# Weights of the experts loaded behind the states and wo, the norm's Newton steps ahead of the low parts, and 16 warm-up products in place of 14

## The chip, the cores and the metric

The kernel runs on all 8 cores of one Trainium2 chip. Each core computes one row of the batch and none talks to another. The time is the device time of the slowest core in microseconds (us).

## What is computed

One block on x of shape (8, 1024, 128) in f32: a layer norm, then `x + attention(xn) + experts(xn)`.

```python
xn = _layernorm(x, axis=-1)
q = silu(xn @ Wq.T); k = silu(xn @ Wk.T); v = xn @ Wv.T        # 16 heads of 64
lr, wd = sigmoid(xn @ Wlr.T) * 0.001, sigmoid(xn @ Wbeta.T) * 0.9
def step(carry, xs):                                          # over 16 chunks of 64 tokens
    p_q = softmax(einsum('bnhd,bDhd->bnhD', qi, W_in), axis=1)
    o = einsum('bnhD,bDhd->bnhd', p_q, W_out)
    p = softmax(einsum('bnhd,bDhd->bnhD', ki, W_in), axis=1)
    grad_out = einsum('bnhD,bnhd->bDhd', -p, vi)
    a = einsum('bDhd,bnhd->bnhD', W_out, vi)
    s = sum(p * a, axis=-1, keepdims=True)
    grad_in = einsum('bnhd,bnhD->bDhd', ki, -(p * a - p * s))
    W_in  = wi * W_in  - li * grad_in
    W_out = wo * W_out - lo * grad_out
x = x + o @ Wo.T + sum over 8 experts of gate_e * (relu(xn @ W1_e + b1_e) @ W2_e + b2_e)
```

The gate of a token keeps the most probable experts until their probabilities sum to 0.8.

## The kernel before

The program of each engine is written out by hand, with semaphores between them. The 1024 tokens of a core are cut into 16 chunks of 64, four chunks to a step of 256 tokens. A unit is one chunk of one quad (4 heads), so there are 64 units, and the main loop has one slot for each. In a slot TensorE does the products of the attention unit and beside them a fixed share of the projections of the next step and of the experts' products (`ups_at`, `ys_at`, `proj_at`).

Products that need more than one pass of the fast f32 format are done with both operands split: the high part `hi` is the value rounded (ScalarE, `split_hi` L453), the low part `lo` is what is left (`value - hi`, VectorE L907 or GpSimd L389), and `mm3` makes three products of 256 columns from them: hi·hi, hi·lo, lo·hi. There are 14 weights to split, each 128 x 512: wq, wk, wv in two halves (n = 0 to 5) and w1 of the eight experts (n = 6 to 13). In the profile's names `wq_hi`, `wq_lo` and so on are those parts, and `xnT_hi`, `xnT_lo` those of the normed and transposed input. A weight is loaded into one of ten landing places (eight in the second half of `qkT`, two in `raw_ring`).

Around the change the work is this:

- **SyncE** (L338 to L369) issues on its queue the first half of x, the six halves of wq, wk, wv, then four of w1, then (once two zero fills are done) w2 (2 MB), b2, the second half of x, and the last four of w1, each of which waits until a landing place is free.
- **ScalarE** first issues on its own queue: `front_s` (the identity and small tables), the states in three transfers (L444: 64 rows of 4 KB; L446 twice: 64 partitions with 8 pieces of 256 B, so 1024 pieces in all), `wo_s` (512 KB) and `row_s`. Then, strictly in this order: high parts of wq, wk, wv; `hi_xnT(0)` and `hi_xnT(1)` (L458); the wait for the states and their scaling (L533); the tanh of head pairs 0 and 1 (L498); two copies of xnT; `split_hi(3)` (second half of wq); tanh of pair 2; `split_hi(4)` (second half of wk); and then the slots.
- **VectorE** makes the layer norm of the first 512 tokens in links 0 to 8: statistics, variance, and after link 3 GpSimd computes a first guess of 1/sqrt with `pow` (L383). Links 4 to 7 are one Newton step on it (L890 to L896), link 8 is `xn` (L902). Between links 3 and 4 VectorE makes `VECTOR_SPLITS` low parts.
- **GpSimd** makes the other low parts. The first of them waits for the whole of `xn` (`xn_ready` 2).
- **TensorE** first does warm-up products on zeros (`b_zm<-ez`, 128x256 f32; each shows as two rows in the profile), `WARM_UP[0]` of them, then transposes two tiles of xn (L616), then does `WARM_UP[1]` more, transposes the other two tiles, and projects q and k of pairs 0, 1 and 2. Pair 0 waits for xnT's parts and for the low parts of wq and wk. Pair 2 waits for VectorE's silu of pair 0 (L984), because it writes the same bank. Then the slots begin. Slot 0 starts with products on `wo_s` and the states.

Three waits decide when the first head pair goes through:

```python
for n in range(3): split_hi(n)
hi_xnT(0)
hi_xnT(1)
eng.wait_ge(state_load, 16 * 3)
eng.activation(w_in, w_in, ACT.Copy, scale=W_IN_SCALE)
for pair in range(FIRST_PAIRS - 1): tanh_qk(0, pair)
```

Of the kernel before, what the change touches and what calls it, by code (L numbers as in the profile page):

```python
# [19 lines left out]
def build(nc, x, wqT, wkT, wvT, w1, w2, b2, front_pack, row_pack, state_pack, woT, out):  # L20
# [3 lines left out]
    PAIRS = HD // P  # L24
    QUADS = PAIRS // 2
    E, _, F = w1.shape
    FT = F // P
    CHUNKS = L // CHUNK
# [16 lines left out]
    with ctx:  # L45
# [6 lines left out]
        def sem(name):  # L52
            return ctx.enter_context(nc.semaphore(name))
# [98 lines left out]
        state_load = sem("state_load")  # L152
        wo_load = sem("wo_load")
# [7 lines left out]
        lo_rest_ready = sem("lo_rest_ready")  # L161
# [61 lines left out]
        LANDED, RING = land.shape[1], raw_ring.shape[1]  # L223

        def raw(n):
            return land[:, n] if n < LANDED else raw_ring[:, (n - LANDED) % RING]
# [2 lines left out]
                 for w, parts in ((wqT, wq_s), (wkT, wk_s), (wvT, wv_s))]  # L229
        SPLIT += [(w1[e], [t[:, e] for t in w1_s]) for e in range(E)]  # L230
        QKV_SPLITS = 6
        VECTOR_SPLITS = 2


        W_IN_SCALE, QK_SCALE = 0.5, 2.0


        WARM_UP = 13, 1
        FIRST_PAIRS = 3
        FFN_SLOT = 3  # L240
        PROJ_SLOT = 3
# [93 lines left out]
        def qk_bank(step, pair):  # L335
            return b_up if step == 0 and pair % 2 else b_proj
# [3 lines left out]
        @block.sync  # L340
        def _(eng):
            def load_x(g):
                eng.dma_start(res[:, g * GT:(g + 1) * GT],
                              x[g * GTOK:(g + 1) * GTOK].rearrange("(t p) d -> p t d", p=P)).then_inc(x_load[g], 16)

            def load_weights(n):

                if n >= LANDED + RING:
                    eng.wait_ge(lo_rest_ready, n - RING - VECTOR_SPLITS + 1)
                eng.dma_start(raw(n), SPLIT[n][0]).then_inc(split_load[n], 16)  # L350

            load_x(0)
            for n in range(QKV_SPLITS):
                load_weights(n)
            for n in range(6, LANDED + RING):
                load_weights(n)
            eng.wait_ge(zeros_set, 1)
            for dst, src in ((w2_s[:], w2.rearrange("e (t f) d -> f e t d", f=P)), (b2_s[0:E], b2)):
                eng.dma_start(dst, src).then_inc(out_load, 16)
            load_x(1)  # L360
            for n in range(LANDED + RING, len(SPLIT)):
                load_weights(n)


            for tile in range(TILES):
                step, t = divmod(tile, 2)
                eng.wait_ge(y_used, (step + 1) * 2 * E - 1 + t)
                eng.wait_ge(attn_added, tile + 1)
                eng.dma_start(out[tile * P:(tile + 1) * P], res[:, tile]).then_inc(out_stored, 16)  # L369
            eng.wait_ge(out_stored, 16 * TILES)  # L370

        @block.gpsimd
        def _(eng):
# [11 lines left out]
            def split_lo(n):  # L385

                _, parts = SPLIT[n]
                eng.wait_ge(hi_ready, n + 1)
                eng.tensor_tensor(parts[1], raw(n), parts[0].bitcast(F32), ALU.subtract)\  # L389
                    .then_inc(lo_rest_ready, 1)  # L390
# [15 lines left out]
            eng.wait_ge(xn_ready, 2)  # L406
            for n in range(VECTOR_SPLITS, QKV_SPLITS - 1):
                split_lo(n)

            for slot in range(SLOTS):  # L410
                if learns(r := slot - 1):

                    step, c, k, _, _ = unit_of(r)
                    bs = slice(2 * k, 2 * k + 2)
                    if c == 0 and k == 0 and step % 2 == 0:
                        eng.wait_ge(rates_ready, step // 2 + 1)
                    eng.wait_ge(a_mm, r + 1)
                    eng.tensor_tensor(states[:, 0:2, bs], states[:, 0:2, bs],  # L418
                                      wd_s[:, :, bs, step * SC + c].unsqueeze(3).broadcast_to([P, 2, 2, CHUNK]),
                                      ALU.mult).then_inc(decayed, 1)  # L420
                if live(r := slot):

                    eng.wait_ge(erec_ready, r + 1)

                    if r >= 2 * QUADS:
                        eng.wait_ge(attn_mm, attended(r))
                    eng.tensor_tensor(pz[:, r // QUADS % 2, r % QUADS], ez[:, r % 2], erec[:, r % 2].unsqueeze(2).broadcast_to([P, 4, CHUNK]),  # L427
                                      ALU.mult).then_inc(p_ready, 1)
                if slot in POOL_GATES_SLOT:
                    for n in POOL_GATE_LINKS:  # L430
                        gates(POOL_GATES_SLOT.index(slot), n)
                if slot == 0:
                    split_lo(QKV_SPLITS - 1)
                if 1 <= slot <= E:
                    split_lo(QKV_SPLITS + slot - 1)
                if slot == GUESS_SLOT:
                    guess_rstd(1)
# [163 lines left out]
        def _(eng):  # L601
# [3 lines left out]
            def mm3(o, a, b, cols):  # L605
                mm(o, a[0], b[0][:, cols], stop=False)
                mm(o, a[0], b[1][:, cols], start=False, stop=False)
                return mm(o, a[1], b[0][:, cols], start=False)
# [43 lines left out]
            def project_qk(step, pair):  # L652
                n = step * PAIRS + pair
                c = slice(pair * P, (pair + 1) * P)
                tok = slice(step * TOK, (step + 1) * TOK)
                if pair == 0:
                    eng.wait_ge(xnT_ready, min(step, 2) + 1)
                if step == 0 and pair == 0:
                    eng.wait_ge(lo_first_ready, VECTOR_SPLITS)
                if step == 0 and pair == PAIRS // 2:  # L660
                    eng.wait_ge(lo_rest_ready, 5 - VECTOR_SPLITS)

                if step == 0 and pair >= 2:
                    eng.wait_ge(qk_ready, n - 1)
                if step:
                    eng.wait_ge(qk_ready, n)
                    if n > PAIRS:
                        eng.wait_ge(vT_ready, n - PAIRS)
                o = qk_bank(step, pair)
                mm3(o[:, 0:TOK], [w[:, c] for w in wq_s], xnT_s, tok)  # L670
                mm3(o[:, TOK:2 * TOK], [w[:, c] for w in wk_s], xnT_s, tok).then_inc(qk_mm, 1)
# [5 lines left out]
            def project_first_v(quad):  # L677
                if quad % 2 == 0:
                    eng.wait_ge(lo_rest_ready, (6 if quad else 3) - VECTOR_SPLITS)

# [11 lines left out]
            def up(i):  # L692
                step, e, half = ffn_of(i)
                if step == 0 and half == 0:
                    eng.wait_ge(lo_rest_ready, QKV_SPLITS - VECTOR_SPLITS + e + 1)

# [54 lines left out]
            eng.wait_ge(warm_set, 1)  # L751
            for part, count in enumerate(WARM_UP):
                for _ in range(count):
# [4 lines left out]
            for pair in range(FIRST_PAIRS):  # L758
                project_qk(0, pair)

            for slot in range(SLOTS):
# [62 lines left out]
                for pair in first_pairs_at(slot)[:1]:  # L824
                    project_qk(0, pair)
# [8 lines left out]
                for pair in first_pairs_at(slot)[1:]:  # L834
                    project_qk(0, pair)
# [30 lines left out]
        def _(eng):  # L866
# [39 lines left out]
            def lo_part(lo, full, hi):  # L906
                return eng.tensor_tensor(lo, full, hi.bitcast(F32), ALU.subtract)  # L907
# [6 lines left out]
            def split_lo(n):  # L914
                _, parts = SPLIT[n]
                eng.wait_ge(hi_ready, n + 1)
                lo_part(parts[1], raw(n), parts[0]).then_inc(lo_first_ready, 1)
# [100 lines left out]

            for n in range(LN_LINKS + 1):
                layernorm(0, n)  # L1020
                if n == 3:
                    for i in range(VECTOR_SPLITS):
                        split_lo(i)
            for part in range(2):
                split_xnT(part)
            for pair in range(FIRST_PAIRS - 1):
# [122 lines left out]
```

## Time and profile before

| what | us |
|---|---|
| median of 3 runs (two near each other, one disturbed) | 280.23 (279.77 to 316.43) |
| the profiled execution | 278.22 |
| its span on the slowest core, 5 | 276.4 |
| spans of the eight cores | 274.3 to 276.4 |
| PE busy of the span | 263.9 |
| DVE, ACT, POOL busy | 180.9, 198.9, 99.6 |

PE is TensorE, PEld its weight loads, DVE VectorE, ACT ScalarE, POOL GpSimd, SP SyncE; a q behind a name is that engine's instruction queue, where DMAs are issued. Times in rows count from the start of the span, and unless a core is named they are those of core 5. In rows of a timeline the first number is the start, the second the duration, and in brackets stands how long the engine sat idle before and what released it. What the profiled execution has beyond its span (278.22 against 276.4) lies outside the first and last instruction. The mean granted clock of TensorE is 0.994 of full speed on every core.

### The profile page before, as it was taken

What the parts mean: (1) busy time and instruction counts of PE and PEld (TensorE: products, weight loads), DVE (VectorE), ACT (ScalarE), POOL (GpSimd) and SP (SyncE); (2) the same over time, 40 slices, a digit from 0 to 9 for tenths busy, and PEclk for the clock granted to TensorE, in tenths of its full rate; (3) what the DMA queues carried; (4) which work ended last, traced back from release to release, by engine and by line L of the source; (5) the groups of instructions that cost most, each with busy time, mean ns of one, the idle gap of its engine ahead of it and who ended that gap; (6) DMA issues with size and microseconds to landing.
All of it is one profiled execution on the core that took longest, in us unless ns stands there. A gap on an engine that the chain in (4) does not pass through costs nothing.

```text
span 276.4 us, 11142 instructions; the slowest of 8 cores (274.3 to 276.4 us)
## 1 busy us (share of the span) xinstructions
PE 263.9 (95%) x4188; PEld 241.9 (88%) x4188; DVE 180.9 (65%) x787; ACT 198.9 (72%) x862; POOL 99.6 (36%) x152
## 2 busy tenths in 40 slices
PE   8589588999999999999999999999999999999996
PEld 6468588899999989999999989999999999999995
DVE  2445878668767868665777667667766667667522
ACT  1378797887767778766877777677767777677771
POOL 2233568553531333222263223322333234224110
PEclk9979999999999999999999999999999999999999
DMA  6997002200000000000000000000000000000000
GB/s 122 291 320 217 5 9 75 73 4 4 4 2 2 5 2 21 0 6 4 0 5 4 0 4 21 2 4 2 4 2 4 2 2 24 4 2 2 4 2 20
DMA packets 6837, 8.82 MB, mean 32 GB/s; under 512 B 1528, under 2 KB 3776, under 8 KB 6784
## 3 DMA queue, kind: packets, MB, share of 16 engines
q1 hardware_dynamic: 5280, 6.82, 8.9%
q10 hardware_dynamic: 1504, 1.29, 1.7%
q8 instruction: 34, 0.56, 0.8%
q14 instruction: 19, 0.16, 0.2%
HBM read 7.59 MB, written 0.52 MB: 29 GB/s over the span
## 4 chain that ended last, share of the span: by engine, by line
PE 87%; DMA 5%; ACT 4%; DVE 2%; issue 1%; ACTq 1%; DVEq 0%
PE b_exp L603 21%; PE b_up L603 15%; PE b_zm L603 14%; PE b_proj L603 12%; PE b_y L603 8%; PE b_ag L603 7%; PE b_ag L819 5%; DMA states<-in_state_pack 5%; PE b_ag L823 2%; PE b_ag L820 2%; ACT ez L525 2%; DVE qkT L984 1%; DVE nmax L1033 0%; ACT tanh_s L498 0%; PE b_exp L649 0%
## 5 line engine op out<-in xcount | busy, mean ns | idle before, releaser
L525 ACT ACTIVATE ez<-b_zm,nmax 128x64 f32<-128x64 f32 x256 | 78.7, 318 | 46.5 <-DVE nmax L1033 46.4
L427 POOL TENSOR_TENSOR pz<-ez,erec 128x256 f32<-128x256 f32 x64 | 39.6, 618 | 121.8 <-DVE erec L1078 121.6
L603 PE MATMUL b_exp<-w_s,hbuf 128*128 128x128 f32 x504 | 66.9, 275 | 0.3 <-issue 0.3
L603 PEld LDWEIGHTS b_exp<-w_s,hbuf 128*128 128x128 f32 x504 | 61.6, 191 | 0.8 <-issue 0.6
L525 ACT ACTIVATION_READ_ACCUMULATOR ez<-b_zm,nmax 128x1 f32 x256 | 53.3, 208 | 0.0
L1033 DVE TENSOR_REDUCE nmax<-b_zm 128x4 f32<-128x256 f32 x64 | 27.1, 424 | 39.6 <-PE b_zm L603 39.3
L519 ACT ACTIVATE hbuf<-b_up,front_s 128x256 f32<-128x256 f32 x112 | 48.9, 512 | 0.7 <-PE b_up L603 0.7
L418 POOL TENSOR_TENSOR states<-states,rates 128x256 f32<-128x256 f32 x60 | 37.4, 624 | 27.3 <-PE b_ag L603 25.2
L1048 DVE TENSOR_TENSOR kv<-b_ag,rates 128x256 f32<-128x256 f32 x60 | 25.5, 425 | 17.9 <-PE b_ag L820 15.6
L603 PE MATMUL b_up<-xnT_hi,w_hi 128*128 128x256 f32 x112 | 32.5, 290 | 0.0
L603 PE MATMUL b_zm<-wo_s,states 64*64 64x128 f32 x512 | 28.7, 294 | 3.9 <-DVE qkT L984 3.0
L603 PE MATMUL b_up<-xnT_hi,w_lo 128*128 128x256 f32 x112 | 31.5, 281 | 0.0
L603 PE MATMUL b_up<-xnT_lo,w_hi 128*128 128x256 f32 x112 | 31.4, 280 | 0.0
L1055 DVE CUSTOM_DVE_ANT_0 pa_tok<-b_ag,p_tok 128x64 f32<-128x64 f32 x120 | 22.2, 222 | 11.6 <-ACT p_tok L556 11.5
L1072 DVE SCALAR_TENSOR_TENSOR g_tok<-b_ag,s_tok,p_tok 128x64 f32<-128x64 f32 x120 | 28.2, 277 | 0.0
L564 ACT ACTIVATE out_map<-b_zm 128x256 f32<-128x256 f32 x64 | 25.8, 403 | 0.0
L603 PE MATMUL b_zm<-qkT,states 64*64 64x128 f32 x512 | 25.8, 269 | 0.0
L1067 DVE TENSOR_TENSOR states<-states,b_ag 128x256 f32<-128x256 f32 x60 | 25.0, 416 | 0.0
L556 ACT ACTIVATE p_tok<-b_ag 128x128 f32<-128x128 f32 x60 | 16.7, 278 | 10.9 <-PE b_ag L823 10.9
L603 PEld LDWEIGHTS b_zm<-wo_s,states 64*64 64x64 f32 x512 | 13.6, 131 | 11.8 <-DVE qkT L984 3.4
L999 DVE SCALAR_TENSOR_TENSOR res<-b_exp,gate,res 128x128 f32<-128x128 f32 x63 | 21.6, 343 | 3.0 <-PE b_exp L603 2.9
L984 DVE SCALAR_TENSOR_TENSOR qkT<-tanh_s,b_proj 128x512 f32<-128x512 f32 x28 | 19.2, 685 | 6.4 <-ACT tanh_s L498 6.4
(154 smaller groups left out, 617.9 us busy)
## 6 DMA issues: line engine op xcount, KB each, us to landing
raw_ring<-in_w SPq DMA_DIRECT2D x6, 256.0 KB, 2.8
res<-in_x SPq DMA_DIRECT2D x2, 256.0 KB, 4.1
qkT<-in_wqT SPq DMA_DIRECT2D x2, 256.0 KB, 7.9
qkT<-in_wkT SPq DMA_DIRECT2D x2, 256.0 KB, 8.7
qkT<-in_wvT SPq DMA_DIRECT2D x2, 256.0 KB, 9.1
wo_s<-in_woT ACTq DMA_DIRECT2D x1, 512.0 KB, 14.6
qkT<-in_w SPq DMA_DIRECT2D x2, 256.0 KB, 10.8
out<-res SPq DMA_DIRECT2D x8, 64.0 KB, 1.6
```

Source lines behind the costliest of these rows:

```text
L418: eng.tensor_tensor(states[:, 0:2, bs], states[:, 0:2, bs], wd_s[:, :, bs, step * SC + c].unsqueeze(3).broadcast_to([P, 2, 2, CHUNK]), ALU ...
L427: eng.tensor_tensor(pz[:, r // QUADS % 2, r % QUADS], ez[:, r % 2], erec[:, r % 2].unsqueeze(2).broadcast_to([P, 4, CHUNK]), ALU.mult).the ...
L519: op = eng.activation(hbuf[:, e % 2, ft], up_bank(i)[:, n * TOK:(n + 1) * TOK], ACT.Relu, bias=b1_s[:, e * FT + ft:e * FT + ft + 1])
L525: return eng.activation(ez[:, r % 2, n], z_ps[:, n % 2, n // 2], ACT.Exp, bias=nmax[:, r % 2, n:n + 1], accum_out=esum[:, r % 2, n:n + 1])
L564: eng.activation(out_map[:, odd, 2 * k:2 * k + 2], map_ps, ACT.Copy).then_inc(map_ready, 1)
L603: return eng.matmul(o, a, b, start=start, stop=stop, **kw)
L984: eng.scalar_tensor_tensor(qkT[:, step % 2, pair // 2, :, :, pair % 2], tanh_s[:, n % 2].rearrange(split, a=2, c=SC), 1.0, qk_bank(step, p ...
L1033: eng.tensor_reduce(nmax[:, r % 2].rearrange("p (a b) -> p b a", b=2), z_ps, AX.X, ALU.max, negate=True)\
L1048: eng.tensor_tensor(kv[:, r % 2].rearrange("p a s d -> p (a s) d"), kv_ps.rearrange("p (a d) -> p a d", d=CHUNK), lr_s[:, k, :, step * SC ...
L1055: op = eng.tensor_tensor_reduce(out=pa_tok[:, h], in0=a_ps[:, h], in1=p_tok[:, r % 2, h], scale=1.0, scalar=0.0, op0=ALU.mult, op1=ALU.add ...
L1067: eng.tensor_tensor(blocks, blocks, grad_ps.rearrange("p h i d -> p i h d"), ALU.add).then_inc(state_ready, 1)
L1072: op = eng.scalar_tensor_tensor(g_tok[:, r % 2, h], a_ps[:, h], s_tok[:, r % 2, h:h + 1], p_tok[:, r % 2, h], ALU.subtract, ALU.mult)
```

## The change

SyncE issues x and three weights, then waits until all three transfers of the states have landed; it issues the other three halves of wq, wk, wv, and then waits until `wo_s` has landed before it issues any w1. VectorE makes one low part in place of two, and makes it after `xn`, so that the Newton links and `xn` follow link 3 with only the guess between them. GpSimd makes the low part of wk as its first, still after `xn_ready` 2. TensorE waits for it before pair 0 by a wait of its own; the counts of the other waits follow `VECTOR_SPLITS`. The warm-up is 14 products ahead of the first transposes and 2 between the transposes, against 13 and 1.

```diff
-        VECTOR_SPLITS = 2
+        VECTOR_SPLITS = 1
...
-        WARM_UP = 13, 1
+        WARM_UP = 14, 2
...
             load_x(0)
-            for n in range(QKV_SPLITS):
+            for n in range(3):
                 load_weights(n)
-            for n in range(6, LANDED + RING):
+            eng.wait_ge(state_load, 16 * 3)
+            for n in range(3, QKV_SPLITS):
+                load_weights(n)
+            eng.wait_ge(wo_load, 16)
+            for n in range(QKV_SPLITS, LANDED + RING):
                 load_weights(n)
...
                 if step == 0 and pair == 0:
                     eng.wait_ge(lo_first_ready, VECTOR_SPLITS)
+                    eng.wait_ge(lo_rest_ready, 2 - VECTOR_SPLITS)
...
             for n in range(LN_LINKS + 1):
                 layernorm(0, n)
-                if n == 3:
-                    for i in range(VECTOR_SPLITS):
-                        split_lo(i)
+            for i in range(VECTOR_SPLITS):
+                split_lo(i)
```

VectorE at the end of the norm's first half, before (link 3 is the row on top; `newton` and `rstd` are the Newton step, `xn` the normed input):

```order
L887 TENSOR_TENSOR var_eps<-var_eps,spread 128x4
L907 TENSOR_TENSOR wq_lo<-qkT,wq_hi 128x512
L907 TENSOR_TENSOR wk_lo<-qkT,wk_hi 128x512
L890 TENSOR_TENSOR newton<-rstd 128x4
L892 TENSOR_TENSOR newton<-newton,var_eps 128x4
L894 TENSOR_SCALAR newton<-newton 128x4
L896 TENSOR_TENSOR rstd<-rstd,newton 128x4
L902 TENSOR_SCALAR xn<-res,mean,rstd 128x128 x4
L907 TENSOR_TENSOR xnT_lo<-b_y,xnT_hi 128x256
```

and the same place in the changed kernel:

```order
L892 TENSOR_TENSOR var_eps<-var_eps,spread 128x4
L895 TENSOR_TENSOR newton<-rstd 128x4
L897 TENSOR_TENSOR newton<-newton,var_eps 128x4
L899 TENSOR_SCALAR newton<-newton 128x4
L901 TENSOR_TENSOR rstd<-rstd,newton 128x4
L907 TENSOR_SCALAR xn<-res,mean,rstd 128x128 x4
L912 TENSOR_TENSOR wq_lo<-qkT,wq_hi 128x512
L912 TENSOR_TENSOR xnT_lo<-b_y,xnT_hi 128x256
```

Both low parts have left the place ahead of the Newton step; that of wq stands behind `xn` now, and that of wk is gone from VectorE.

SyncE's first issues in the changed kernel, from x to w2 (`state_load` and `wo_load` are the semaphores of the states' and wo's transfers, `qkT<-in_w` and `raw_ring<-in_w` are w1):

```order
L343 DMA res<-in_x 128x4x128
L350 DMA qkT<-in_wqT 128x512
L350 DMA qkT<-in_wkT 128x512
L350 DMA qkT<-in_wvT 128x512
L350 DMA qkT<-in_wqT 128x512 [waits state_load]
L350 DMA qkT<-in_wkT 128x512
L350 DMA qkT<-in_wvT 128x512
L350 DMA qkT<-in_w 128x512 [waits wo_load]
L350 DMA qkT<-in_w 128x512
L350 DMA raw_ring<-in_w 128x512 x2
L363 DMA w_s<-in_w 128x32x128 [waits zeros_set]
```

No issue has changed its place in the queue; the two waits are new, and before all of these rows up to `raw_ring` stood without a wait.

GpSimd after the guess, in the changed kernel:

```order
L387 TENSOR_TENSOR rstd<-var_eps,minus_half 128x4
L393 TENSOR_TENSOR wk_lo<-qkT,wk_hi 128x512
L393 TENSOR_TENSOR wv_lo<-qkT,wv_hi 128x512
L393 TENSOR_TENSOR wq_lo<-qkT,wq_hi 128x512
L393 TENSOR_TENSOR wk_lo<-qkT,wk_hi 128x512
L431 TENSOR_TENSOR pz<-ez,erec 128x256
```

The first `wk_lo` is the row that VectorE had; the rest stood in this order before.

## Rows read from the trace of the kernel before

**Rows 1.** The page: busy time by engine, and TensorE's clock in 40 slices.

```profile
PE 263.9 (95%) x4188; PEld 241.9 (88%) x4188; DVE 180.9 (65%) x787; ACT 198.9 (72%) x862; POOL 99.6 (36%) x152
PEclk9979999999999999999999999999999999999999
```

**Rows 2.** The chain that ended last, 0 to 60 us: start, us, what.

```profile
2.42 13.25 DMA states<-in_state_pack
15.69 0.63 ACT states L533
17.58 0.98 PE b_proj L603 x6
```

**Rows 3.** Timeline of ACT: start, us, instruction, idle before and releaser.

```profile
9.80 0.63 ACT L453 ACTIVATE wk_hi<-qkT 128x512 fp32r<-128x512 f32 x1 [1.32 <-DMA qkT<-in_wkT]
10.95 0.63 ACT L453 ACTIVATE wv_hi<-qkT 128x512 fp32r<-128x512 f32 x1 [0.52 <-DMA qkT<-in_wvT]
13.05 0.39 ACT L458 ACTIVATE xnT_hi<-b_y 128x256 fp32r<-128x256 f32 x1 [1.47 <-PE b_y L616]
...
16.23 0.58 ACT L498 ACTIVATE tanh_s<-b_proj 128x512 f32<-128x512 f32 x1
...
17.90 0.65 ACT L453 ACTIVATE wq_hi<-qkT 128x512 fp32r<-128x512 f32 x1
...
19.09 0.63 ACT L453 ACTIVATE wk_hi<-qkT 128x512 fp32r<-128x512 f32 x1
```

**Rows 4.** Timeline of DVE, from the low parts to the first part of xnT.

```profile
10.46 0.69 DVE L907 TENSOR_TENSOR wk_lo<-qkT,wk_hi 128x512 fp32r<-128x512 f32 x1 [1.26 <-ACT wk_hi L453]
11.07 0.15 DVE L890 TENSOR_TENSOR newton<-rstd 128x4 f32<-128x4 f32 x1
...
11.86 1.11 DVE L902 TENSOR_SCALAR xn<-res,mean,rstd 128x128 f32<-128x128 f32 x4
13.47 0.42 DVE L907 TENSOR_TENSOR xnT_lo<-b_y,xnT_hi 128x256 fp32r<-128x256 f32 x1 [0.50 <-ACT xnT_hi L458]
```

**Rows 5.** Timeline of POOL: the guess and low parts.

```profile
6.90 1.02 POOL L383 TENSOR_TENSOR rstd<-var_eps,minus_half 128x4 f32<-128x4 f32 x1 [4.79 <-DVE var_eps L887]
13.05 1.27 POOL L389 TENSOR_TENSOR wv_lo<-qkT,wv_hi 128x512 fp32r<-128x512 f32 x1 [5.12 <-DVE xn L902]
...
19.86 1.27 POOL L389 TENSOR_TENSOR wk_lo<-qkT,wk_hi 128x512 fp32r<-128x512 f32 x1
```

**Rows 6.** Timeline of PE: warm-up, pair 0 (first and last), slot 0, pair 4.

```profile
4.25 5.73 PE L603 MATMUL b_zm<-ez 128*128 128x256 f32 x19
...
13.95 0.54 PE L603 MATMUL b_proj<-xnT_hi,wq_hi 128*128 128x256 f32 x1 [0.28 <-DVE xnT_lo L907]
...
15.14 0.41 PE L603 MATMUL b_proj<-xnT_hi,wk_lo 128*128 128x256 f32 x1
...
18.49 0.45 PE L603 MATMUL b_zm<-wo_s,states 64*64 64x128 f32 x8
...
21.80 0.28 PE L603 MATMUL b_proj<-xnT_hi,wq_hi 128*128 128x256 f32 x1
```

**Rows 7.** Busy time in a stretch: PE, PEld, DVE, ACT, POOL; clock, DMA share, GB/s.

```profile
14.00:17.40 3.40, 2.84 (x12) 2.54 (x12) 0.99 (x2) 1.73 (x5) 0.32 (x1) 0.50 1.02 336
```

**Rows 8.** DMA, 8.5 to 11 us: ACT's queue (packets, MB, share of 16 engines).

```profile
q10 hardware_dynamic: 579, 0.14, 30.2%
```

**Rows 9.** DMA, 11 to 15 us, and then 18 to 24 us: all packets.

```profile
DMA packets 980, 1.35 MB, mean 338 GB/s; under 512 B 454, under 2 KB 460, under 8 KB 980
...
DMA packets 853, 1.73 MB, mean 289 GB/s; under 512 B 6, under 2 KB 6, under 8 KB 853
```

**Rows 10.** DMA issues by line, 0 to 60 us: size, median us to landing.

```profile
raw_ring<-in_w SPq DMA_DIRECT2D x6, 256.0 KB, 2.8
...
qkT<-in_wkT SPq DMA_DIRECT2D x2, 256.0 KB, 8.7
```

**Rows 11.** Timeline of ACT on core 0: high part of wv, tanh of pair 0.

```profile
10.52 0.63 ACT L453 ACTIVATE wv_hi<-qkT 128x512 fp32r<-128x512 f32 x1 [1.11 <-DMA qkT<-in_wvT]
...
15.27 0.58 ACT L498 ACTIVATE tanh_s<-b_proj 128x512 f32<-128x512 f32 x1
```

## The prediction

> **What bounds the kernel now.** I read the page first. TensorE is busy 263.9 of 276.4 us, and its clock is full except in two early slices [rows 1]. So nearly everything behind the start is TensorE's own work in a fixed order, which this change doesn't touch: a gain or a loss can only come from the first 20 us, and the rest moves as a block. The 12.5 us in which TensorE is not busy are mostly waits in the first 40 us.
>
> The chain of waits comes next. Its first long piece is the states' transfer, 13.25 us up to 15.67, followed by their scaling on ACT [rows 2]. The reader is to see there that ACT, an engine that takes its work strictly in order, holds back the tanh of pair 0 until 16.23 [rows 3], though the product that it reads was made from 13.95 on [rows 6]. Behind it the chain runs through DVE's silu to pair 2 on PE at 17.58 and slot 0 at 18.49 [rows 2, 6].
>
> The timelines show a second chain just under it, that of xn. The guess of 1/sqrt is there at 6.90 + 1.02 = 7.92 [rows 5], but DVE goes on with the Newton step only at 11.07, as it first waits for the high part of wk and makes its low part [rows 4]; xn starts at 11.86 and ends at 12.97. PE has no work from the end of its warm-up, 4.25 + 5.73 = 9.98, to 12.6 [rows 6], and from 14.0 to 17.4 its granted clock is 0.50, so 1.2 GHz in place of 2.4 [rows 7].
>
> **The change part by part.**
>
> *Newton ahead.* Four links take 11.86 - 11.07 = 0.79 and xn 1.11 [rows 4]. From 7.95 they end at 9.85, so 3.1 us are freed on DVE. They don't arrive whole. ACT makes the high part of wv before that of xnT, and wv lands for it at 10.95, whose row ends at 11.58, with the next row of ACT starting about 0.1 before that [rows 3]. So `xnT_hi` starts at 11.5 in place of 13.05. From its start to pair 0 on PE before it was 13.95 - 13.05 = 0.90 [rows 3, 6]. Pair 0 then starts at 12.4, a gain of 1.55. What is late next is thus the landing of wv, a transfer that the change leaves where it was.
>
> *Low parts moved.* DVE's of wq (0.69, as that of wk took [rows 4]) now runs from 9.85 to 10.55, hidden under ACT's wait for wv; without that cover it would delay `xnT_lo` by at most 0.69. POOL's of wk starts when the high part is made, 9.80 + 0.63 [rows 3], and takes 1.27 [rows 5]: done at 11.7, 0.7 before pair 0. That of wv follows, done at 13.0 in place of 14.3. Both cost nothing. If wk landed 0.7 later, POOL would be late, where DVE's 0.69 would not.
>
> *Longer warm-up.* 19 rows in 5.73 us are 0.30 each [rows 6], two rows to a product, so a product is 0.4 to 0.9 by its clock and I take 0.45 at the high clock that they have at the end. The first transposes then start at 9.98 + 0.45 = 10.4, two more products end at 11.4 and the second pair of transposes at 11.7. ACT wants the first at 11.5 and the second at 11.9: hidden. Were wv early, this would cost up to 0.8. PE's gap ahead of pair 0 shrinks from 2.6 us to 0.7. So I take the clock as full: the six products of a pair take 0.98 [rows 2], not the 15.14 + 0.41 - 13.95 = 1.60 of before [rows 6]. Bounds of the term: 0 (clock as before) to 0.62 on pair 0.
>
> *States ahead of weights.* The trace of before doesn't show ACT's queue alone, so I bound it. From 8.5 to 11 us it moved 579 packets, nearly all the 256 B pieces of the states, in 30.2% of 16 engines over 2.5 us, which is 20.9 ns each [rows 8]. At 11 us some 454 small ones are left [rows 9], and by then x and three weights have landed (wv 10.95 [rows 3]), so nothing of SP competes any more. Alone they take 454 x 20.9 / 16 ns = 0.6 us if the engines fill up, and about 4 as in the stretch of before if they gain nothing. ACT started about 0.7 behind the last small packets (15.0 to 15.69). The states are there at 12.3 at best and at 15.7 at worst. I take 12.6, nearer to the packets' own time since the engines were full in those stretches (338 GB/s [rows 9]) and two thirds of them were SP's. Then the scaling of the states runs from 12.6 to 13.2, the product of pair 0 is there at 12.4 + 0.98 = 13.4, and the tanh starts at 13.4 in place of 16.23: 2.8 us earlier. PE is late last, by 0.2.
>
> The Trainium skill speaks against this step. Its page "DMA: Bandwidth & Descriptors", section "Specifications", says that transfers below 512 B are not at line rate because the engine must read, modify and write. By that rule the 256 B pieces are slow by themselves and taking SP's weights away frees little; the states would stay near 15.7 and the gain near 0. The 20.9 ns of a piece [rows 8] (12 GB/s for an engine, against 338 / 16 = 21 with large ones [rows 9]) agree that small pieces are slower per byte, but not slow enough to fill the 4 us. It is the second rival below.
>
> *Weights behind the states.* This is the added wait, and it has a price. SP sees the states at 12.6 and issues the second wq and wk at 12.6 and 13.1. Queued behind SP's wait are all of these, w1, w2, b2 and the second x. To landing it takes 2.8 with free queues and 8.7 in the crowd of before [rows 10]. I take 2.8, as only wo (512 KB, 1.5 to 1.8 us at 338 to 289 GB/s [rows 9]) is under way, and 0.9 for each that follows (256 KB at 289 GB/s). wq is there at 15.4, wk at 16.3, wv at 17.2. ACT wants the first at 17.90 - 2.8 = 15.1 and the second at 19.09 - 2.8 = 16.3 [rows 3]. That is 0.3 late and on time. Who waits for it: pair 2's tanh on ACT, and by way of POOL's `wk_lo`, ended at 21.13, PE's pair 4 at 21.80 [rows 5, 6], so 0.6 of slack. I count 0.2; the bounds are 0 and, with 8.7 to landing, 22 - 16.3 - 0.6 = 5.
>
> *w1 behind wo.* wo goes right behind the states, from 12 to 13.8, and is seen at 14.5; slot 0 wants it at 18.49 - 2.8 = 15.7 [rows 6]. The w1 follow the second wv without a gap. w2 and the second x end some 2 us later than before, near 29, and are first needed past 35. All of it costs 0, and were wo slow it would cost slot 0 its lateness.
>
> **Sum.** On core 5 it is 2.8 - 0.2 = 2.6. Core 0 sets a smaller one: wv_hi at 10.52 puts the tanh at 10.52 + 0.55 + 0.90 + 0.98 = 12.95 against 15.27 [rows 11], 2.3. The slowest core may be another afterwards, so I take 2.5. The profiled execution, 278.22 (span 276.4), becomes 275.7 (273.9). The median shown, 280.23, is 2.0 above the profiled execution, and less 2.5 it is 277.7: the forecast. That is 0.9%, within the 2% that a measurement of this kernel can tell from no change.
>
> **The rivals.**
>
> *The clock stays low.* PE's stretch from 10 to 14 us still has a gap and light work. If 1.2 GHz comes again for 3.4 us [rows 7], pair 0 takes 0.6 more and what follows, now without cover from the states, about as much again and a little: 1.5 in all. Gain 1.0, time 279.2. For it: the clock fell the last time after such a stretch. Against: the gap was 2.6 and would be 0.7.
>
> *The pieces are slow by themselves, and the held weights come late.* States at 15.7 as before, so Newton's gain stays hidden behind them; SP issues the second wq at 15.7 and the second wk at 16.2, which land at 18.5 and 19.4 or later, against 17.90 and 19.09 wanted. It decides from a wk landing past 19.09 + 0.6. Price 0.3 to 0.9 with 2.8 to landing, more in a crowd: time 280.8, slower than before.
>
> *The held weights eat half.* The states come at 12.6 but wo's large packets keep the second wq to some 5 us to landing, 17.6. That is 2.5 late, less 0.6 of slack: gain 0.9, time 279.3.
>
> *More is freed.* With fewer transfers in flight wk and wv land sooner too, by up to 1 us, and the whole start follows: gain 3.5, time 276.7.
>
> **How the numbers follow.** The forecast has 0.58, the clock 0.12, the slow pieces 0.08, half eaten 0.12, more freed 0.10. The range that takes in the forecast's bounds, the clock and half eaten is 276.0 to 280.0; the slow pieces lie above. Faster by over 2% would need 5.6 us, more than the sum of everything freed: 0.02. Slower by over 2% needs the far bound of the held weights: 0.02. Within 2%: 0.96.
>
> **What would show it.** In the changed profile: xn starts near 8.8; ACT's wait for the states is under 0.5 us and no longer the longest piece of the chain; the states land near 12.6; pair 0 starts near 12.4 at clock 1.00 and no slice is at 0.50 behind 10 us; slot 0 starts near 15.7; ACT waits 0 to 0.5 for the second wq. The forecast is wrong if the states land past 14, if ACT waits over 1 us for the second wq or wk, or if slot 0 starts earlier by 2.5 us and the span doesn't follow.

## The result, and the profile after

The changed kernel takes 278.33 us against 280.45 for the kernel before (medians of 16 runs each). The ratio is 0.9936 with a 95% interval of 0.9912 to 0.9961, so it is 1.8 us faster (1.1 to 2.5). That ratio, like every ratio and mean below, leaves out the executions in which one die took over 1% longer than the other at a lower clock, or the time lay over 1.5% above the fastest of the same kernel. The forecast was 277.7, a gain of 2.5. The two profiled executions alone would mislead: 278.22 before and 279.21 after. The time is that of the slowest of eight cores, and in these two executions the cores have drawn apart. The spans of the changed kernel:

```profile
core 2: 273.3 us, clock 1.000
core 3: 276.9 us, clock 0.988
...
core 6: 277.4 us, clock 0.994
core 7: 273.8 us, clock 1.000
```

Before, they lay within 2.1 us of each other, all at clock 0.994. Now four cores end at 273.3 to 273.8, two at 275.2 and 275.3, and two at 276.9 and 277.4. Over all runs the slowest core lies 2.2 us above the mean one now, and lay about 2.0 above it in the runs of the kernel before beside the experiments, so the wide spread belongs to this pair of executions more than to the change. It still serves for the question what the late cores lose. The chain that ended last on core 6, in its first 60 us, has two transfers where it had one [rows 2]:

```profile
2.43 10.18 DMA states<-in_state_pack
13.00 6.17 DMA qkT<-in_wkT
```

The transfer of the states takes 10.18 us here and took 13.25 on core 5 before, and the second wk has stepped into the chain. The rows of before are those of core 5, whose states came last of all eight; a table below compares each core with itself. The same on ACT, core 6, to be laid beside [rows 3]:

```profile
11.33 0.63 ACT L457 ACTIVATE wv_hi<-qkT 128x512 fp32r<-128x512 f32 x1 [0.95 <-DMA qkT<-in_wvT]
12.63 0.63 ACT L537 ACTIVATE states<-states 128x512 f32<-128x512 f32 x1
13.74 0.60 ACT L502 ACTIVATE tanh_s<-b_proj 128x512 f32<-128x512 f32 x1 [0.48 <-PE b_proj L607]
...
15.47 0.63 ACT L457 ACTIVATE wq_hi<-qkT 128x512 fp32r<-128x512 f32 x1
16.12 0.60 ACT L502 ACTIVATE tanh_s<-b_proj 128x512 f32<-128x512 f32 x1
19.19 0.63 ACT L457 ACTIVATE wk_hi<-qkT 128x512 fp32r<-128x512 f32 x1 [2.47 <-DMA qkT<-in_wkT]
```

and on core 2, where nothing waits for it:

```profile
16.26 0.62 ACT L457 ACTIVATE wk_hi<-qkT 128x512 fp32r<-128x512 f32 x1
```

The tanh of pair 0 starts at 13.74 with PE as its last releaser, no longer the states. Then ACT stands 2.47 us for the second wk. On cores 0, 1 and 3 it stands 1.1 to 2.0. DVE and PE of core 6 show how much of what is won at slot 0 is left a little later [rows 4, 6]:

```profile
7.52 0.16 DVE L895 TENSOR_TENSOR newton<-rstd 128x4 f32<-128x4 f32 x1 [1.21 <-POOL rstd L387]
...
8.31 1.12 DVE L907 TENSOR_SCALAR xn<-res,mean,rstd 128x128 f32<-128x128 f32 x4
```

```profile
12.74 0.39 PE L607 MATMUL b_proj<-xnT_hi,wq_hi 128*128 128x256 f32 x1 [1.38 <-DVE xnT_lo L912]
...
16.02 0.45 PE L607 MATMUL b_zm<-wo_s,states 64*64 64x128 f32 x8
...
21.21 0.38 PE L607 MATMUL b_proj<-xnT_hi,wq_hi 128*128 128x256 f32 x1 [1.75 <-POOL wk_lo L393]
```

Slot 0 starts at 16.02 and pair 4 at 21.21: PE stood 1.75 us for the low part of the late wk. In the kernel before, this same core 6 started slot 0 at 16.74 and pair 4 at 21.54:

```profile
16.74 0.70 PE L603 MATMUL b_zm<-wo_s,states 64*64 64x128 f32 x8
```

So core 6 gained 0.7 us at slot 0, and not the 2.5 that lie between it and core 5 of before. Each core against itself, in the two profiled executions (us; a minus is a loss):

| core | slot 0 earlier | slot 1 earlier | span shorter | second wk, issue to landing |
|---|---|---|---|---|
| 0 | 1.0 | 0.1 | 0.0 | 5.9 |
| 1 | 0.6 | -1.1 | -1.0 | 5.9 |
| 2 | 1.7 | 1.7 | 2.0 | 3.3 |
| 3 | 1.2 | -0.7 | -2.2 | 6.3 |
| 4 | 2.2 | 2.2 | 2.2 | 3.1 |
| 5 | 3.2 | 2.8 | 3.0 | 3.8 |
| 6 | 0.7 | -0.2 | -1.4 | 6.2 |
| 7 | 1.4 | 1.4 | 1.6 | 3.5 |

Slot 0 comes 1.5 us earlier on the mean core. The four cores whose wk landed within 4 us keep that; the four with 5.9 to 6.3 have lost it, or all but 0.1, by slot 1. On cores 3 and 6 more is lost behind slot 1. This is a cost that no wait shows. Busy time by stretch on core 6 (PE, PEld, DVE, ACT, POOL, then granted clock, DMA share, GB/s):

```profile
14.00:17.00 3.00, 2.27 (x29) 1.77 (x28) 1.62 (x3) 2.63 (x6) 0.81 (x1) 1.00 0.83 139
21.00:29.00 8.00, 7.66 (x63) 6.78 (x63) 3.68 (x12) 6.00 (x24) 2.60 (x4) 0.79 0.97 286
```

From 14 to 17 the clock is 1.00, where core 5 had 0.50 before [rows 7] and core 6 itself 0.95. Behind PE's wait it falls, to 0.79 on the mean of 21 to 29, and there PE is busy 7.66 of 8 us, so each lost cycle counts. Core 3, whose wait for the low part was 1.26 us, has 0.65 in the same stretch; cores 0 and 1, with 0.40 and 1.04, keep 1.00. The transfers from 14 to 17 move 139 GB/s, against 336 in nearly the same stretch of core 5 before [rows 7]. SyncE issued the two weights a third of a microsecond apart:

```profile
12.63 0.33 SPq L350 DMA_DIRECT2D qkT<-in_wqT  x1
13.00 0.44 SPq L350 DMA_DIRECT2D qkT<-in_wkT  x1
```

```profile
qkT<-in_wqT SPq DMA_DIRECT2D x1, 256.0 KB, 2.8
...
qkT<-in_wkT SPq DMA_DIRECT2D x1, 256.0 KB, 6.2
```

The last number of the two rows just above is the time from issue to landing: the first took the 2.8 that it was given, and the second, 0.4 us behind it in the same queue, took 6.2. The engines were not idle meanwhile. From 14 to 17 on core 6 SyncE's queue alone was moving, and it kept them busy (packets, MB, share of 16 engines):

```profile
q1 hardware_dynamic: 220, 0.42, 82.7%
```

That is 0.827 x 48 / 220 = 0.18 us of an engine for a packet (16 engines over 3 us are 48).

### The profile page after: what moved, and what is told of

Read it like the earlier page. It is cut to its first block, busy times and chain, and to the rows that moved or that the text cites. A ratio compares the mean times of both kernels' runs of the same rounds, so it can differ in the third digit from the quotient of the medians.

```text
span 277.4 us, 11150 instructions; the slowest of 8 cores (273.3 to 277.4 us)
## 1 busy us (share of the span) xinstructions
PE 264.7 (95%) x4192; PEld 242.6 (87%) x4192; DVE 180.2 (65%) x786; ACT 198.9 (72%) x862; POOL 101.1 (36%) x153
## 4 chain that ended last, share of the span: by engine, by line
PE 86%; DMA 6%; ACT 4%; DVE 1%; issue 1%; ACTq 1%; SPq 0%; DVEq 0%
PE b_exp L607 21%; PE b_up L607 15%; PE b_zm L607 14%; PE b_proj L607 11%; PE b_y L607 8%; PE b_ag L607 7%; PE b_ag L824 5%; DMA states<-in_state_pack 4%; PE b_ag L828 2%; PE b_ag L825 2%; DMA qkT<-in_wkT 2%; ACT ez L529 2%; DVE qkT L989 0%; PE b_exp L653 0%; ACT tanh_s L502 0%
```

## The experiments

Each has one edit on the changed kernel, unless it says otherwise. Ratios are to the kernel before, on the same chip, with 95% intervals. The last three columns are means over the runs that count: the span of a core, the span of the slowest core, and how many of the eight cores had a mean clock under 0.997.

| kernel | ratio (interval) | core | slowest | low clock |
|---|---|---|---|---|
| the kernel before | 1 | 276.2 | 278.1 to 278.3 | 7.8 |
| the change | 0.9936 (0.9912 to 0.9961) | 274.3 | 276.5 | 1.3 |
| e1 Newton first, no holds, old warm-up | 1.0030 (1.0003 to 1.0058) | 277.0 | 279.2 | 7.0 |
| e9 Newton first, no holds, new warm-up | 1.0024 (0.9996 to 1.0053) | 277.4 | 279.1 | 6.8 |
| e2 holds alone | 0.9958 (0.9933 to 0.9983) | 275.6 | 277.0 | 7.5 |
| e5 both, old warm-up | 0.9977 (0.9945 to 1.0009) | 275.0 | 277.4 | 4.5 |
| e3 no wait for wo | 0.9921 (0.9890 to 0.9952) | 274.2 | 276.0 | 0.8 |
| e8 w1 behind the second wv | 0.9928 (0.9897 to 0.9960) | 274.1 | 275.9 | 0.6 |
| e6 all six ahead of the hold | 0.9957 (0.9928 to 0.9987) | 275.2 | 277.0 | 3.6 |
| e11 second weights behind wo too | 0.9991 (0.9947 to 1.0035) | 275.3 | 278.0 | 2.2 |
| e4 five ahead of the hold | 0.9898 (0.9857 to 0.9939) | 274.0 | 275.3 | 0.7 |
| e12 the same again | 0.9898 (0.9858 to 0.9938) | 274.1 | 275.5 | 0.5 |
| e10 four ahead of the hold | 0.9894 (0.9848 to 0.9941) | 273.6 | 275.4 | 0.5 |

### e1 and e9: the Newton step without the holds

Both undo the two waits of SyncE; e1 also has the warm-up of before.

```diff
-            for n in range(3):
-                load_weights(n)
-            eng.wait_ge(state_load, 16 * 3)
-            for n in range(3, QKV_SPLITS):
-                load_weights(n)
-            eng.wait_ge(wo_load, 16)
-            for n in range(QKV_SPLITS, LANDED + RING):
+            for n in range(QKV_SPLITS):
+                load_weights(n)
+            for n in range(6, LANDED + RING):
                 load_weights(n)
...
-        WARM_UP = 14, 2
+        WARM_UP = 13, 1
```

Expected of e1:

> No hold on SyncE and the warm-up of before; only the Newton step ahead of the low parts, with the low part of wk on GpSimd. Theory A (the held-back weights come late on some cores because SyncE's queue, once it has run dry, is slow to fill again): the second wk is never waited for by ACT; the tanh of pair 0 still waits for the states (near 15.3 to 16.2), so the gain is 0 to 0.7 us, ratio 0.998 to 1.000. Rival B (the gain of the change comes from xn alone, the holds give nothing): ratio 0.990 to 0.994, the tanh of pair 0 near 13.5.

Measured: 1.0030, slower than before by the least margin, outside both expectations. ACT, PE and the stretch behind, on core 3 of e1, the core with the longest pause:

```profile
14.96 0.63 ACT L533 ACTIVATE states<-states 128x512 f32<-128x512 f32 x1 [3.38 <-DMA states<-in_state_pack]
```

```profile
13.19 0.28 PE L603 MATMUL b_up<-xnT_hi,wk_lo 128*128 128x256 f32 x1
16.85 0.58 PE L603 MATMUL b_proj<-xnT_hi,wq_hi 128*128 128x256 f32 x1 [3.38 <-DVE qkT L985]
```

```profile
17.50:24.00 6.50, 6.50 (x37) 4.11 (x36) 2.19 (x5) 3.88 (x14) 3.17 (x3) 0.56 1.00 287
```

PE makes pairs 0 and 1 early, at full clock, and then stands 3.38 us until the states have let the tanh through. Behind that gap the clock is 0.56 for 6.5 us in which PE is busy all the time: 37 rows there, against 74 in 17.5 to 24 at clock 1.00 in the run before. In the kernel before, on core 5, the slow clock lay ahead of the states' arrival, where PE would have waited anyway [rows 7]. So the early xn with nothing else trades a slow stretch that was covered for one that is not; core 6 of the kernel before, with a pause of 1.98 us ahead of pair 2 and clock 0.80 from 17.5 to 24, was in that case already. My prediction had no term for it. The pause alone doesn't fix the clock: in the same execution core 0 has 0.74 behind 3.10 us, and core 1 keeps 1.00 behind 3.22.

The Trainium skill, page "TensorE: Matmul & The Clock Gate", section "Part 1: The HAM clock gate", says that "the default state is throttled, and activity releases the throttle". The rows agree in part: on core 3 the clock falls behind the wait, but it then stays at 0.56 over 6.5 us in which PE is busy all the time, and on core 1 it doesn't fall.

Expected of e9, written after e1:

> The changed kernel without both holds: the early Newton step and the warm-up of 14 and 2. Theory G (without the holds PE makes pairs 0 and 1 early and then stands until the states, near 14 to 15.5, and the granted clock falls behind that gap, where the products are on the path): as in the run with the early Newton step alone, clock under 1.00 in 17.5 to 24 us on 3 or more cores, ratio 0.998 to 1.004. Rival (the longer warm-up cures it): clock 1.00 on 7 or 8 cores, ratio 0.992 to 0.997.

Measured: 1.0024, 6.8 low cores; in the profiled execution seven cores have a clock under 1.00 from 17.5 to 24. Core 1 has the same gap, 3.06 us ahead of pair 2, and clock 0.54 behind it. The longer warm-up ahead of pair 0 did not help against a gap behind pair 1. Theory G holds.

### e2: the holds alone

The kernel before with the two waits of SyncE as in the change.

> The two holds on SyncE alone; norm, low parts and warm-up as before. Theory A: the states land near 12, the tanh of pair 0 starts when PE has its product (b_proj from 13.95 at the low clock, tanh near 15.5), gain on that path 0.7 us, but ACT waits 0.5 to 2 us for the second wk on some cores; ratio 0.998 to 1.004. Rival B: ratio 1.000, no wait for wk over 0.3.

Measured: 0.9958, better than I expected, with hardly a wait for wk (0.27 us on one core). The states are no longer the last releaser; PE's slow products are (core 5):

```profile
13.62 0.62 ACT L537 ACTIVATE states<-states 128x512 f32<-128x512 f32 x1
15.10 0.60 ACT L502 ACTIVATE tanh_s<-b_proj 128x512 f32<-128x512 f32 x1 [0.86 <-PE b_proj L607]
```

```profile
14.00:17.50 3.50, 3.37 (x17) 3.08 (x16) 1.36 (x3) 1.96 (x6) 0.00 (x0) 0.54 0.93 163
```

I had overlooked that with xn late, ACT asks for the second wk late too, at 18.40 on this core in place of 16.3. A late transfer costs only what it is later than its reader.

### e5: the change with the old warm-up

```diff
-        WARM_UP = 14, 2
+        WARM_UP = 13, 1
```

> The changed kernel with the warm-up of before (13 and 1 products). Theory D (the longer warm-up is what keeps the clock): PE has nothing from its last warm-up product near 10.0 to pair 0 near 12.4 but the transposes and one product, and on most cores the granted clock is 0.50 somewhere between 14 and 20 us; ratio 0.996 to 1.002. Rival (the early xn alone keeps it): the second transposes come sooner, the clock stays 1.00 there on at least 6 of 8 cores, ratio 0.991 to 0.996 as the changed kernel's.

Measured: 0.9977 with 4.5 low cores, against 0.9936 with 1.3. Theory D holds by the clocks. By the two point values the warm-up is worth about 0.4%, some 1.1 us; the intervals overlap, so that size is likely and not shown. Core 5, where x came late and PE had a gap of 1.85 us ahead of the transposes and 1.18 behind them:

```profile
11.16 0.41 PE L620 MATMUL b_y<-front_s,xn 128*128 128x128 f32 x2 [1.85 <-DVE xn L907]
...
13.40 0.55 PE L607 MATMUL b_proj<-xnT_hi,wq_hi 128*128 128x256 f32 x1 [1.18 <-DVE xnT_lo L912]
```

```profile
14.00:17.50 3.50, 3.37 (x16) 3.08 (x16) 1.22 (x2) 1.76 (x5) 0.49 (x1) 0.50 0.87 171
17.50:24.00 6.50, 6.50 (x38) 4.11 (x38) 2.73 (x7) 4.67 (x15) 3.17 (x3) 0.58 0.99 299
```

### e3, e8 and e7: why the second wk is late

e3 leaves out the wait for wo. e8 has w1 wait for the second wv in its place, so nothing is queued behind wk but wv:

```diff
-            eng.wait_ge(wo_load, 16)
+            eng.wait_ge(split_load[5], 16)
```

> The changed kernel without the wait for wo. Theory A: the wait for wo was over before SyncE came to it, so nothing moves; the second wk lands as late as in the changed kernel (ACT waits for it 1 to 2.5 us on some cores), ratio as the changed kernel's, 0.991 to 0.996. Rival C (it is the w1 transfers queued right behind that crowd out the second wk): the same lateness or more, ratio 0.995 to 1.000.

> The changed kernel, but w1 and everything behind it waits for the second wv in place of wo, so that only three transfers are queued when SyncE begins again. Rival C (the transfers queued behind crowd out wk): wk lands by 16 on every core, no wait of ACT for it, slowest core under 275, ratio 0.986 to 0.991. Theory A (the refill is slow whatever is queued behind): wk is waited for on some cores by 1 us or more, ratio 0.991 to 0.996.

Measured: 0.9921 and 0.9928, both within a step of the change. Of e3's cores three wait for the second wk, by 0.4, 0.8 and 1.0 us. On core 2 of e8 wk was issued at 12.82 and the next transfer behind wv only at 19.18, and still:

```profile
18.54 0.63 ACT L457 ACTIVATE wk_hi<-qkT 128x512 fp32r<-128x512 f32 x1 [1.58 <-DMA qkT<-in_wkT]
```

So w1 queued behind it doesn't make wk late (rival C falls), and the wait for wo neither helps nor hurts that can be seen.

e7 runs the change on core 0 alone, and hands its result out for all eight rows, so seven rows are not computed:

> The changed kernel on core 0 alone, its result handed out for all eight rows. Theory E (the dip behind the refill is the cores of the chip starting again at one time, so contention for memory): no dip, 256 KB of the second wq, wk, wv land 2.5 to 4 us from issue, packets 2 KB near 100 ns throughout. Rival F (a queue that has run dry is slow to fill by itself): the same dip, 14 to 17 us under 200 GB/s, wk 5 to 6.5 us from issue.

Measured, in its one execution:

```profile
15.96 0.63 ACT L457 ACTIVATE wk_hi<-qkT 128x512 fp32r<-128x512 f32 x1
```

```profile
14.00:17.00 3.00, 2.52 (x29) 2.09 (x30) 2.01 (x4) 2.99 (x9) 1.47 (x2) 1.00 0.77 214
```

```profile
qkT<-in_wkT SPq DMA_DIRECT2D x1, 256.0 KB, 3.2
```

wk lands 3.2 us from issue, and the stretch moves 214 GB/s. Core 0 itself had 5.9 us and 98 GB/s with all eight cores running, and 279 GB/s in the kernel before. The packets tell the two theories apart better than the rate. From 14 to 17, e7 first and then core 0 of the change:

```profile
q1 hardware_dynamic: 350, 0.64, 76.6%
```

```profile
q1 hardware_dynamic: 156, 0.29, 92.7%
```

Alone a packet takes 0.766 x 48 / 350 = 0.105 us of an engine, near the 100 ns that theory E named; with eight cores it takes 0.29, on engines that are as busy. So the dip with eight cores is slow packets, and not engines without work, which speaks for theory E, contention among the cores. What is left of the dip alone, 214 GB/s at a share of 0.77, speaks for a smaller part of theory F. It is one execution, and half of the cores of the full run had no late wk either, so neither share is shown, nor is what the cores contend for.

### e11: the dose doubled

The second wq, wk and wv wait for wo as well as for the states.

```diff
             eng.wait_ge(state_load, 16 * 3)
+            eng.wait_ge(wo_load, 16)
             for n in range(3, QKV_SPLITS):
                 load_weights(n)
-            eng.wait_ge(wo_load, 16)
```

> The changed kernel with the second wq, wk and wv held back until wo has landed too, about 1.5 to 2 us longer. Theory A: what the changed kernel loses on its late cores is the lateness of wk past its slack, so now every core waits 2 to 4 us for wq and wk together, the clock falls on some, and the slowest core is 1.5 to 4 us later than in the changed kernel; ratio 0.998 to 1.008. Rival (the spread of the cores has another cause, the lateness is covered): ratio as the changed kernel's, 0.991 to 0.996.

Measured: 0.9991, the whole gain gone by the point value; six of its twelve runs count, so the interval is wide. Of its profiled execution, at 281.65 us, only the waits are read. Even on core 1, whose clock stayed at 1.00:

```profile
15.83 0.63 ACT L457 ACTIVATE wq_hi<-qkT 128x512 fp32r<-128x512 f32 x1 [0.87 <-DMA qkT<-in_wqT]
```

All eight cores but one wait for the second wq, by 0.3 to 2.2 us. Theory A had 2 to 4 us on every core, which is too much; the direction and the ratio are as it said. Lateness past the reader is what costs.

### e6, e4, e12 and e10: how many weights ahead of the hold

The wait for the states stands behind all six halves (e6), behind five (e4, and again e12), or behind four (e10), in place of three; w1 stays behind wo. For five:

```diff
-            for n in range(3):
+            for n in range(5):
                 load_weights(n)
             eng.wait_ge(state_load, 16 * 3)
-            for n in range(3, QKV_SPLITS):
+            for n in range(5, QKV_SPLITS):
```

> The changed kernel with all six halves of wq, wk, wv issued at once and only w1 and what follows behind the waits for the states and wo. Theory A: no wait for the second wk on any core, states seen at 13.5 to 14.5, tanh of pair 0 at 14 to 15, slowest core 274 to 276, ratio 0.987 to 0.993; the dip in the transfers falls on w1. Rival (five ahead are already all that the states can bear, six push them back to where they were before): states at 15 or later, ratio 0.994 to 0.999.

> The changed kernel with the second wq and wk issued ahead of the wait for the states, so only the second wv and w1 stand behind it. Theory A: ACT waits under 0.2 us for the second wk on every core, the dip in the transfers falls on the second wv and w1, which nothing waits for; the states land later than in the changed kernel (13.5 to 14.5), which costs the tanh of pair 0 up to 1 us; slowest core 273.5 to 275.5, ratio 0.985 to 0.991. Rival B (the spread of the cores has nothing to do with the weights): ratio as the changed kernel or worse, 0.993 to 0.998.

> The changed kernel with one weight more, the second wq, ahead of the wait for the states. Theory A: the first weight of the refill is now the second wk, which lands 3 to 4 us after its issue near 12.5, so ACT waits under 0.3 us for it on nearly all cores, and the states come between those of the changed kernel and of five ahead (12.5 to 13.7); ratio 0.985 to 0.991, as good as five ahead or better. Rival: the first transfer of a refill is as late as the second was, ACT waits 1 us or more for wk on some cores, ratio 0.991 to 0.996.

> The kernel with five weights ahead of the wait once more, beside these on one chip: ratio 0.986 to 0.992, clock 1.00 on 7 or 8 cores and no wait of ACT for the second wk. If the first result was luck, 0.992 to 0.996 as the changed kernel's.

Measured: 0.9957 with six, 0.9898 twice with five, 0.9894 with four. With six the ratio is the rival's, though the states are taken up at 13.1 to 15.2 us and not at 15 or later on all cores; where they are late, e1's clock trap is back (core 4):

```profile
14.78 0.63 ACT L535 ACTIVATE states<-states 128x512 f32<-128x512 f32 x1 [3.65 <-DMA states<-in_state_pack]
```

```profile
17.50:24.00 6.50, 6.50 (x40) 4.35 (x40) 2.56 (x6) 4.19 (x14) 3.16 (x3) 0.63 0.97 252
```

With five, ACT waits 1.0 to 1.6 us for the states (0.6 to 1.6 in e12) and on no core for wk; here core 6 of e4, the same dip of the transfers, and the spans:

```profile
13.77 0.63 ACT L537 ACTIVATE states<-states 128x512 f32<-128x512 f32 x1 [1.54 <-DMA states<-in_state_pack]
...
17.16 0.62 ACT L457 ACTIVATE wk_hi<-qkT 128x512 fp32r<-128x512 f32 x1
```

```profile
14.00:17.00 3.00, 1.46 (x24) 1.19 (x22) 1.28 (x2) 2.78 (x7) 0.48 (x1) 1.00 0.64 132
```

```profile
core 2: 273.1 us, clock 1.000
...
core 7: 275.0 us, clock 1.000
```

The dip is there as in the change (132 GB/s), but it falls on transfers that nobody waits for. With four, the states come sooner than with five, and three cores wait for wk by 0.5 to 1.1 us, more than the 0.3 that I expected. The mean core is the fastest of all (273.6), the slowest like that of five.

Four or five ahead of the hold come out below both kernels: 276.8 to 277.1 us, 1.0% under before, and 0.4% under the change. Their intervals reach into that of the change, so the second is likely rather than shown; three results, of six runs each, and the narrower spread of the cores (slowest less mean 1.3 to 1.8 us, against 2.2 with the change and 2.0 before) point the same way.

## Why the prediction was right, and where it missed

- **Newton ahead.** The step ends as worked out: on core 6 the links run from 7.52, xn from 8.31, and `xnT_hi` then waits for wv, as predicted, to 11.87. Pair 0 follows 0.87 behind it, against 0.90, and the tanh 1.00 behind that, against 0.98. What was missing is that this step alone brings nothing or a small loss (e1, e9), as it moves PE's pause behind pair 1.
- **Low parts moved.** Taken to cost nothing. On cores 0, 3 and 4 GpSimd's low part of wk, begun behind xn and beside VectorE's low part of wq, took some 1.65 us in place of 1.27 and was the last that pair 0 waited for. On cores 3 and 4 that is 0.1 us; on core 0 it ended at 13.09, where `xnT_lo` was there at 12.29, so up to 0.8.
- **States ahead of weights.** Right, and for the reason given: SyncE saw them at 11.2 to 12.6, against 12.6, and as its weights ran out, ACT's queue filled the engines with the small pieces: 627 packets from 8 to 9 us on core 5, at a share of 99.7%, against 269 at 32.0% before. The rival that took the pieces to be slow by themselves would have left the states near 15.7; the measurement decides against it. The rule that it drew on, that of the Trainium skill's page "DMA: Bandwidth & Descriptors", section "Specifications", on transfers under 512 B, agrees in its direction with these rows: ACT's packets moved 0.18 MB in that microsecond, so 180 GB/s, against 338 of small and large packets together [rows 9].
- **Longer warm-up.** That it is hidden is right. Its worth was likely mis-sized: I gave the clock to the small gap and bounded the term by 0.62. By e5 it is some 1.1 us, by point values, and without it 4.5 cores fall to the low clock, against 1.3. The rival "the clock stays low" was right about the mechanism for a kernel without it.
- **Weights behind the states.** This is the step that failed in size. The first of them landed in 2.8, as taken. For the second I added 0.9 us, the rate of a full queue, and got 16.3; on core 6 it landed 6.2 us from its issue and was taken up at 19.19. Its cost was put at 0.2. PE's wait at pair 4 is 1.75 there, and on cores 3 and 6 the clock falls behind it. This is the rival "the held weights eat half" in kind. Its gain of 0.9 lies outside the measured interval (1.1 to 2.5), and its cause is not borne out: it had the second wq late, which landed in 2.6 to 3.5 on every core, and wo, which landed at 13.9 on core 6, had no packets left in the stretch of the dip.
- **w1 behind wo.** Right, no cost can be seen (e3).
- **The sum.** 2.5 us forecast, 1.8 measured; the forecast lies at the edge of the interval. I had added it up on core 5, whose states came last of all (taken up at 15.69, the other seven at 13.62 to 14.74), and on core 0. The mean core had less to win: slot 0 came 1.5 us earlier, 3.2 on core 5 and 1.0 on core 0, where 2.3 was worked out. Then the late wk took it back on four cores. Over all runs the mean core is 1.9 us shorter and the slowest 1.5 to 1.7, so most of what is missing is missing on the mean core too. The profiled execution before was a low one (278.22 against a median of 280.45) and the one after a high one (279.21 against 278.33), so this pair shows less than the runs do, and how the 1.8 splits over the terms is not shown. One term too high and one put at 0.2 that cost more: that the sum came near is in part luck.

## What to carry to other kernels

Hold a transfer back only behind as many others as its first readers leave room for: work out for each held transfer when its reader will ask for it after the gain, and allow the worst core's time from issue to landing when all cores start again at once (6.3 us here for the second of two), not the rate of a full queue. When a step makes TensorE's input early, ask where TensorE will stand next: a pause that moves from ahead of a covered stretch to ahead of a busy one can cost more in clock than the step gains. With eight cores, compare each core with itself, work out the sum for several of them and not for the one with the most to win, and look at the spread over cores and runs before explaining a difference of 1%.

## What the hardware showed that I had not expected

- When all eight cores held their weights back and issued them again at about the same time, the transfers moved 98 to 227 GB/s from 14 to 17 us by core, against 267 to 333 before, with the engines at a share of 0.78 to 1.06; one core alone moved 214. Two transfers issued 0.4 us apart landed 2.8 and 6.2 us from their issue on core 6, and 2.8 and 3.3 on core 2.
- The 256 B pieces of the states, which shared the engines with 2 KB rows, were taken up by ACT at 11.95 to 12.79 once those rows were held back, in place of 13.62 to 15.69: 2.1 us earlier on the mean core.
- A pause of 3.1 to 3.4 us was followed by a granted clock of 0.54 to 0.56 over 6.5 us on the two cores shown (e1 and e9), where PE did half as many products or fewer, and by 1.00 on core 1 of e1. In the changed kernel a wait of 1.26 us on core 3 was followed by 0.65 over 8 us.
